# First expert layer: all experts on all tokens, or the two chosen experts per token in 23 sorted slots

## The chip, the core and the metric

One core of a Trainium2 chip runs the whole program. The core has a matrix engine (PE, with its weight loads listed apart as PEld), a vector engine (DVE), an activation engine (ACT), GpSimd (POOL) and a queue engine that only issues transfers (SP), and 16 DMA engines between its on-chip memory (SBUF) and the device memory. The engines run their own instruction streams and meet by semaphores. The metric is the time of one execution in device microseconds (us), as a median of several.

## The reference

The program is a network over 1250 tokens of 1024 features: a graph convolution, a layer of four experts, a second graph layer with eight relations, and a layer of eight experts, each behind a layer norm and added to its input. The change is in the first expert layer, which computes, with `x` the normalised tokens:

```python
# E = 4 experts, K = 2 chosen, 1024 -> 512 -> 1024
logits = xf @ wr + br
topk_vals, topk_idx = jax.lax.top_k(logits, K)
gates = jax.nn.softmax(topk_vals, axis=-1)
h = gelu(einsum('nd,edh->enh', xf, w1) + b1)
y = einsum('enh,ehd->end', h, w2) + b2
c = einsum('eh,ehd->ed', gelu(b1), w2) + b2      # what an expert gives for a zero token
c_sum = c.sum(axis=0)
out = einsum('nk,nkd->nd', gates, y_sel - c_sel + c_sum)   # *_sel: the token's two experts
x = x + out
```

So only two of the four experts' outputs enter a token's result; `y - c` is `(gelu(..) - gelu(b1)) @ w2`, and `c_sum` is one row added to every token. All of it is fp32.

## The kernel before

The 1250 tokens are ten tiles of 128 rows (the last has 98), held in SBUF as `X`. The order of the work is written out by hand, engine by engine: each engine's program is one straight list with loops, and `wait_ge` on counted semaphores orders the engines among each other. In order of time the program normalises and encodes the tokens, sums the edges of the first graph layer over 184 slots (to 510 us), multiplies by the decoder (L823), normalises (LN2: statistics on DVE, rows by `normalise`, transposition of each row tile on PE at L725, copies to `xh` on ACT), multiplies by the routing weights (L834), picks the two best experts on DVE and works out `gates`, runs the first expert layer, normalises again (LN3), runs 16 relation units (8 relations, two halves of columns each: L912 to L914), root and gate products with the sums over the edges, and last the second expert layer (LN4, routing at L1004, a sort of the tokens by expert on DVE with two small PE products at L1014 to L1019, and 18 slots of 128 sorted tokens, gathered by POOL at L678 and scattered at L683).

A fast matrix product in this kernel is made of three: a fp32 number is split into a high part in a reduced format (fp32r) and a low part, and high by high, low by high and high by low are summed. The splitting is done by ACT (`piece_h`: high part by a copy) and DVE (`piece_l`, L1584: the rest). A product that is not split (L823, L1004) takes fp32 operands as they are; each such matmul leaves two records in the trace.

The first expert layer goes over all four experts with all ten tiles. Each expert takes three groups of tiles (3, 4 and 3 of them), and for each group its weights are loaded again by SP into `raw` (2 MB for w1, two 1 MB loads for w2) and split again into `wh` and `wl`. In a group PE makes the hidden layer transposed (L860 to L862, weights stationary, 384 or 512 tokens moving), ACT applies the gelu with the bias, DVE takes off gelu(b1) and splits the result into `hh` and `hl`, PE makes the output rows (L878 to L880), and DVE adds them to `X` with the token's gate for that expert (0 where it was not chosen):

```python
v.scalar_tensor_tensor(X[:, m:m + 1, cols], v_bank[...], gates[:, m, e], X[:, m:m + 1, cols], ALU.mult, ALU.add)
```

An unused row of the last tile carries the sum of gelu(b1) @ w2 along; two products spread it with b2 to all partitions (`sel_sum`, L890, L891), and DVE adds it to each tile before the statistics of LN3 (`finish`). After the last group come the standard deviation of all ten tiles at once on ACT, `normalise(3, ..., split=True)` with the transposes of all tiles, and then the relation units (`split_unit`), which write their products to `y_dram` from ACT.

Of the kernel before, what the change touches and what calls it, by code (L numbers as in the profile page):

```python
# [21 lines left out]
F32 = mybir.dt.float32  # L22
# [8 lines left out]
P = 128  # L31
# [31 lines left out]
E0 = 4  # L63
HID = 512
# [8 lines left out]
MOEG = [(7, 3), (0, 4), (4, 3)]  # L73
MOE_POS = [0, 3, 7]
SUMROW = LAST

# [7 lines left out]
SPLIT_Y = 2 * E0 * len(MOEG)  # L84
# [15 lines left out]
A_UP = A_LIN + NT  # L100
A_Y = A_UP + E0 * KH * len(MOEG)
# [4 lines left out]
V_DOWN = V_ROUTE + len(TOKG) + 1  # L106
V_ROOT = V_DOWN + E0 * 2 * NT
# [10 lines left out]

RAW_Y = 16 * 3 * E0 * len(MOEG)
FREE_Y = 13 * E0 * len(MOEG)  # L120
# [10 lines left out]
def build(nc, a, out):  # L131
    ctx = ExitStack()
    with ctx:
# [14 lines left out]
        gate0_dram = dram("gate0_rows", (NPAD, D))  # L148
        xn_dram = dram("xn_rows", (NPAD, D))
# [25 lines left out]
        xh = place("xh", "xt", [P, KD, NPAD], F32R)  # L175
        xl = place("xl", "u", [P, KD, NPAD], F32R)
# [5 lines left out]

        hh = place("hh", "xn", [P, KH, HALF], F32R)
        hl = place("hl", "os", [P, KH, HALF], F32R)
        h_raw = place("h_raw", "os", [P, KH, HALF])
# [52 lines left out]
        sel_sum = place("sel_sum", "sel", [P, P])  # L238
        pad_mask = sb("pad_mask", [P, 3])
# [27 lines left out]
        b_up = sb("b_up", [P, E0 * KH])  # L267
        g_up = sb("g_up", [P, E0 * KH])
        g_up2 = sb("g_up2", [P, E0 * KH])
        b2_rows = place("b2_rows", "b2", [E0, D])  # L270
        w_route = sb("w_route", [P, KD, E0])
        route_h = sb("route_h", [P, KD, E0], F32R)
        route_l = sb("route_l", [P, KD, E0], F32R)
# [8 lines left out]
        gates = sb("gates", [P, NT, E0])  # L282
# [64 lines left out]
        (w_in,), (tok_rows_in,) = sems(2, "w_in"), sems(4, "tok_rows_in")  # L347
        tok_b1_in, tok_b2_in, tok_x_in, tok_w1_in, tok_w2_in = sems(2, "tok_b1_in", "tok_b2_in", "tok_x_in", "tok_w1_in", "tok_w2_in")
# [9 lines left out]
        (y_in,) = sems(RING1, "y_in")  # L358
        (gate0_out,) = sems(2, "gate0_out")
        (unit_in,) = sems(2, "unit_in")  # L360
        (gate_in,) = sems(4, "gate_in")
# [21 lines left out]
        agg_ready, agg_t_ready = sem("agg_ready"), sem("agg_t_ready")  # L383
        gelu_b_ready, hidden_ready = sem("gelu_b_ready"), sem("hidden_ready")
        sum_col_ready, hidden_h_ready = sem("sum_col_ready"), sem("hidden_h_ready")
        exp_in, exp_ready = sem("exp_in"), sem("exp_ready")
# [7 lines left out]
        route_parts_ready = sem("route_parts_ready")  # L394
# [12 lines left out]
        def rows_of(m):  # L407
            return P if m < NT - 1 else LAST

# [6 lines left out]
        def _(sp):  # L416
# [22 lines left out]
            for dst, src in (  # L439
                (b_enc[:], a["b_enc"]), (b_up[:], a["b_up"]), (b2_rows[:], a["L0_ffn_b2"]),  # L440
# [18 lines left out]

            sp.wait_ge(slot_summed, RING0 + SLOTS)  # L460
            with sp.Fori(0, E0) as e:
                for g in range(len(MOEG)):
                    i = len(MOEG) * e + g

                    sp.wait_ge(wl_ready, 16 * i + 1)
                    src = a["L0_ffn_w1"][bass.ds(e, 1), :, :].rearrange("e (k p) n -> p (e k) n", p=P)
                    sp.dma_start(raw[:], src).then_inc(raw_in, 16)
                    sp.wait_ge(wl_ready, 16 * i + 9)
                    for h in range(2):
                        src = a["L0_ffn_w2"][bass.ds(e, 1), :, h * HALF:(h + 1) * HALF].rearrange("e (k p) n -> p (e k) n", p=P)  # L470
                        sp.dma_start(raw[:, h * KH:(h + 1) * KH, :], src).then_inc(raw_in, 16)
# [6 lines left out]
            sp.wait_ge(wl_ready, 8 * SPLIT_Y + 1)  # L478
            relation(0, 0)

            sp.wait_ge(stats_ready, 3)
            sp.dma_start(x3_dram.rearrange("(m p) d -> p m d", p=P), X[:]).then_inc(x3_stored, 16)
            sp.wait_ge(wl_ready, 8 * SPLIT_Y + 9)
            relation(0, 1)
            with sp.Fori(1, REL) as r:
# [32 lines left out]
            for h in range(2):  # L518
                for j in range(2):
                    rows = slice(4 * j * P, 4 * (j + 1) * P)  # L520
                    sp.dma_start(gate_raw[h][:, 4 * j:4 * j + 4, :], wide(top[h][rows, :])).then_inc(gate_in[2 * h + j], 16)
# [54 lines left out]
            sp.wait_ge(xn_stored, 16 * NT)  # L576
# [21 lines left out]
        def _(pool):  # L598
# [36 lines left out]

            pool.wait_ge(inv_stored, 16)
# [37 lines left out]
            pool.wait_ge(xn_stored, 16 * NT)  # L674
# [14 lines left out]
            for s in range(TSLOTS):  # L689
# [7 lines left out]
                pool.wait_ge(tok_x_in[s % 2], 16 * (s // 2 + 1))  # L697
# [11 lines left out]
        def _(pe):  # L709
# [18 lines left out]
            def t_slot(n):  # L728
                return n % 2

# [79 lines left out]

            pe.wait_ge(agg_ready, 1)
# [15 lines left out]
            def route(q, products, n, rows):  # L827


                for g, (lo, cnt) in enumerate(TOKG):  # L830
                    pe.wait_ge(v_read, q + g - 1)
                    for k in range(KD):
                        for i, (weights, xT) in enumerate(products):
                            last = mm(v_bank[(q + g) % 2][0:n, 0:cnt], weights[:, k, :], xT[:, k, lo:lo + cnt],  # L834
# [58 lines left out]
            with pe.Fori(0, E0 - 1) as e:  # L893
                expert(e)
# [1063 lines left out]
```

## Time and profile before

| | us |
|---|---|
| median of 3 runs | 2952.43 (2949.90 to 2956.50) |
| the execution that was profiled | 2949.92 |
| its span in the trace | 2948.1 |
| PE busy | 2699.1, 92% of the span |
| DVE busy | 1438.8, 49% |
| ACT busy | 770.8, 26% |
| POOL busy | 753.1, 26% |

The profile is of one execution; times in the trace count from the span's start. A row of a timeline gives the start, the duration, the engine, the line of the kernel and the operation, and in brackets how long the engine was idle before and what it waited for; consecutive equal instructions are joined (x8). Busy time of PE includes the overlap of matmuls that follow each other, so the spacing of the starts tells how fast they go through.

### The profile page before, as it was taken

How to read it: one execution, taken by the hardware profiler on the slowest of the kernel's cores; microseconds unless marked ns; L12 is line 12 of the kernel's file. 1: busy time of each engine (PE TensorE's matmuls, PEld its weight loads, DVE VectorE, ACT ScalarE, POOL GpSimd, SP SyncE). 2: the span in 40 equal slices, each digit the busy share in tenths (PEclk: the TensorE clock that was granted, in tenths of full speed). 3: DMA queues.
4: the chain of work that ended last, by engine and by line, in shares of the span. 5: the costliest groups of instructions: out<-in, count | busy, mean ns of one | idle time of the engine just before them, and what ended most of it. 6: DMA issues, size and time to landing. Idle time of an engine off the chain costs nothing. (4 is left out here: it accounts for less than half of the span.)

```text
span 2948.1 us, 32102 instructions
## 1 busy us (share of the span) xinstructions
PE 2699.1 (92%) x11118; PEld 2015.5 (68%) x11118; DVE 1438.8 (49%) x2405; ACT 770.8 (26%) x1257; POOL 753.1 (26%) x738
## 2 busy tenths in 40 slices
PE   5996988979999997999999999999999997985997
PEld 3552333458888775888888888887777775854776
DVE  8875666554555465010010010103888887856654
ACT  2001222032333322121121121212444444123332
POOL 1226664000000001554510000012554542002443
PEclk9998999979999997999999999999999998996999
DMA  3016665003333323222232222233777876455873
GB/s 135 1 64 176 183 177 152 10 29 115 114 114 107 121 78 123 76 86 96 79 103 78 77 105 78 75 121 126 248 217 249 263 241 237 129 196 202 294 266 146
DMA packets 170263, 404.17 MB, mean 137 GB/s; under 512 B 25200, under 2 KB 25968, under 8 KB 170168
## 3 DMA queue, kind: packets, MB, share of 16 engines
q0 software_dynamic: 56384, 168.89, 18.6%
q1 hardware_dynamic: 86568, 184.20, 17.9%
q10 hardware_dynamic: 27216, 49.86, 4.6%
q8 instruction: 55, 0.90, 0.1%
q14 instruction: 40, 0.33, 0.0%
HBM read 331.94 MB, written 75.25 MB: 138 GB/s over the span
## 5 line engine op out<-in xcount | busy, mean ns | idle before, releaser
L1584 DVE TENSOR_TENSOR wl<-raw,wh 128x512 fp32r<-128x512 f32 x328 | 205.8, 687 | 801.2 <-ACT wh L1082 655.9
L912 PE MATMUL pair<-wh,xh 128*128 128x512 f32 x1280 | 498.8, 390 | 1.7 <-DVE xl L1333 1.7
L913 PE MATMUL pair<-wh,xl 128*128 128x512 f32 x1280 | 498.6, 390 | 0.0
L914 PE MATMUL pair<-wl,xh 128*128 128x512 f32 x1280 | 498.5, 389 | 0.0
L668 POOL DMA_INDIRECT rows_y<-y_rows,l_row x184 | 221.9, 1206 | 308.9 <-PE pair L938 159.6
L1082 ACT ACTIVATE OS<-pair 128x512 f32<-128x512 f32 x170 | 101.4, 596 | 743.6 <-PE pair L914 640.9
L912 PEld LDWEIGHTS pair<-wh,xh 128*128 128x128 f32 x1280 | 240.7, 188 | 52.1 <-issue 2.1
L913 PEld LDWEIGHTS pair<-wh,xl 128*128 128x128 f32 x1280 | 240.7, 188 | 50.1
L914 PEld LDWEIGHTS pair<-wl,xh 128*128 128x128 f32 x1280 | 240.7, 188 | 50.0
L1082 ACT ACTIVATE high_y<-rows_y,l_inv 128x1024 fp32r<-128x1024 f32 x154 | 176.6, 1151 | 253.2 <-DMA rows_y<-y_rows,l_row 241.9
L1082 ACT ACTIVATE wh<-raw 128x512 fp32r<-128x512 f32 x328 | 193.2, 626 | 184.7 <-PE pair L880 162.0
L1680 DVE SCALAR_TENSOR_TENSOR low_y<-rows_y,l_inv,high_y 128x1024 fp32r<-128x1024 f32 x154 | 196.7, 1282 | 85.5 <-ACT high_y L1082 84.6
L631 POOL DMA_INDIRECT XT<-h_rows,l_src x184 | 174.5, 948 | 111.2 <-issue 47.3
L808 PE MATMUL pair<-XT,XN 128*128 128x504 f32 x368 | 199.7, 679 | 0.0
L644 POOL DMA_INDIRECT inv_ring<-inv_count,at_ring x184 | 178.5, 970 | 71.0 <-issue 52.7
L640 POOL COPY at_ring<-l_inv_at 128x8 int32 x23 | 5.4, 235 | 677.1 <-PE pair L914 666.7
L1503 DVE TENSOR_TENSOR U<-pair,U 128x512 f32 x184 | 126.9, 690 | 92.8 <-PE pair L808 33.2
L860 PE MATMUL pair<-xh,wh 128*128 128x384 f32 (+1 forms) x384 | 138.4, 360 | 10.0 <-DVE wl L1584 10.0
L956 PE MATMUL pair<-wh,xh 128*128 128x512 f32 x320 | 137.3, 429 | 1.2 <-ACT OS L1082 1.2
L878 PE MATMUL pair<-wh,hh 128*128 128x512 f32 x320 | 125.9, 394 | 12.5 <-DVE hl L1620 10.8
L861 PE MATMUL pair<-xl,wh 128*128 128x384 f32 (+1 forms) x384 | 137.2, 357 | 0.0
L862 PE MATMUL pair<-xh,wl 128*128 128x384 f32 (+1 forms) x384 | 137.1, 357 | 0.0
(280 smaller groups left out, 4609.0 us busy)
## 6 DMA issues: line engine op xcount, KB each, us to landing
y_rows<-OS ACTq DMA_DIRECT2D x160, 256.0 KB
raw<-in_L_gnn_weight SPq DMA_DIRECT2D x16, 2048.0 KB, 8.6
raw<-in_L_ffn_w SPq DMA_DIRECT2D x12, 2048.0 KB, 8.7
raw<-in_L_ffn_w SPq DMA_DIRECT2D x24, 1024.0 KB, 6.2
tok_raw<-in_L_ffn_w SPq DMA_DIRECT2D x8, 2048.0 KB, 13.7
tok_raw<-in_L_ffn_w SPq DMA_DIRECT2D x16, 1024.0 KB, 16.0
U<-in_L_ffn_b SPq DMA_DIRECT2D x18, 512.0 KB
x_rows<-X SPq DMA_DIRECT2D x1, 5120.0 KB, 15.3
```

The costliest lines, as they stand in the source:

```text
L631: pool.indirect_dma_start(rows_h2[:, s % RING0, :], None, h2_dram, bass.IndirectOffsetOnAxis(ap=l_src[:, s:s + 1], axis=0)).then_inc(rows_ ...
L644: pool.indirect_dma_start(inv_ring[:, k:k + 1], None, inv_rows, bass.IndirectOffsetOnAxis(ap=at_ring[:, 0, k:k + 1], axis=0)).then_inc(inv ...
L668: pool.indirect_dma_start(rows_y[s % RING1][:], None, y_rows, bass.IndirectOffsetOnAxis(ap=l_row8[:, s:s + 1], axis=0)).then_inc(y_in[s % ...
L808: mm(sum_bank[s % 4][:, 0:EMBC], hot[:, s % RING, :], rows_h2[:, s % RING0, 0:EMBC], start=True, stop=True).then_inc(slot_summed, 1)
L860: mm(o, wh[:, k, part], xh[:, k, cols], start=(k == 0), stop=False)
L912: mm(o, xh[:, k, cols], wh[:, k, :], start=(k == 0), stop=False)
L913: mm(o, xl[:, k, cols], wh[:, k, :], start=False, stop=False)
L914: last = mm(o, xh[:, k, cols], wl[:, k, :], start=False, stop=(k == KD - 1))
L956: mm(o, xh[:, k, cols], wh[:, k, :], start=(k == 0), stop=False)
L1082: return nc.scalar.activation(dst, src, func, **kw)
L1584: v.tensor_tensor(wl[:, k, :], raw[:, k, :], wh[:, k, :].bitcast(F32), ALU.subtract).then_inc(wl_ready, 1)
L1680: v.scalar_tensor_tensor(low_y[s % RING1][:], rows_y[s % RING1][:], l_inv[:, s:s + 1], high_y[n % 3][:].bitcast(F32), ALU.mult, ALU.subtra ...
```

## The change

The layer computes only the chosen experts. After routing, DVE builds 2 x 1250 pairs of token and choice (20 columns of 128) and four extra pairs of a zero token, one for each expert, whose outputs are those of gelu(b1) alone. It sorts the pairs by expert into 23 slots of 128 such that a slot has one expert (`ESLOTS`), with two small products and 20 further ones on PE, and so gets for each slot the list of rows to gather, the rows to scatter to and the expert. The normalised rows are stored to `xn_dram` by SP (10 transfers) while they are transposed. The fp32 weights of all four experts lie in SBUF at once (`exp_w`, over the regions of `XT`, `U`, `W` and `raw`), loaded by SP from before the decoder product on as the regions come free. For a slot, POOL gathers 128 rows, PE transposes them (8), ACT copies them, PE multiplies by w1 without splitting (8 matmuls of 128x512), DVE adds the bias, ACT applies the gelu, DVE takes off gelu(b1) (the rows of bias and of gelu(b1) come by one 512 KB broadcast on SP per slot), PE transposes the result (4), ACT copies, PE multiplies by w2 (8 matmuls), DVE copies to `exp_out`, and POOL scatters that to `pair_dram`. Which expert's weights a matmul reads is decided by a register, loaded once per slot. Outputs of the four extra pairs, read back as `c_rows`, give the row `csum_rows`; POOL adds it to `X`, and DVE adds a tile's two rows of pairs with its gates. LN3 is done tile by tile, and the first relation unit is interleaved with it, one tile behind.

Smaller edits that go with it: gelu(b1) is made and turned into rows on PE and ACT between the aggregation and the decoder product; the routing product of LN2 is not split and is interleaved with the transposes; the mask of the last tile comes ahead of its statistics; `xh` and `xl` lie tile by tile; relation 0's first weights are loaded in slot 11 and split in slot 22; the store of `X` for later comes after the load for the second unit.

```diff
@@ SP
-            with sp.Fori(0, E0) as e:
-                for g in range(len(MOEG)):
...
-                    sp.dma_start(raw[:], src).then_inc(raw_in, 16)
...
+            for m in range(NT):
+                sp.wait_ge(xn_ready, NT + m + 1)
+                sp.dma_start(xn_dram[m * P:(m + 1) * P, :], ln2_rows[:, m, :]).then_inc(xn_stored, 16)
...
+            for s in range(ESLOTS):
+                e = sp.value_load(exp_of[0:1, s:s + 1], min_val=0, max_val=E0 - 1)
+                if s >= 1:
+                    sp.wait_ge(exp_hm_ready, s)
+                bias_rows(e)
...
+            sp.wait_ge(exp_x_full, 2 * ESLOTS)
+            sp.dma_start(b2_rows[:], a["L0_ffn_b2"]).then_inc(c_in, 16)
+            sp.wait_ge(exp_put_done, 16 * ESLOTS)
+            sp.dma_start(c_rows[:], pair_dram[N_NODES:N_NODES + E0, 0, :]).then_inc(c_in, 16)
+            for m in range(NT):
+                if m >= 4:
+                    sp.wait_ge(x3_tile_ready, m - 3)
+                rows = slice(m * P, m * P + rows_of(m))
+                for k, dst in enumerate((pair0, pair1)):
+                    sp.dma_start(dst[0:rows_of(m), m, :], pair_dram[rows, k, :]).then_inc(parts_in[m % 4], 16)
@@ POOL
+            for s in range(ESLOTS):
+                if s + 2 < ESLOTS:
+                    pool.wait_ge(exp_x_full, 2 * s + 2)
+                    gather_expert(s + 2)
+                if s >= 2:
+                    put_expert(s - 2)
...
+            pool.wait_ge(csum_kept, 1)
+            for m in range(NT):
+                pool.tensor_tensor(X[:, m, :], X[:, m, :], csum_rows[:], ALU.add).then_inc(csum_added, 1)
@@ PE
+            pe.wait_ge(gelu_b_ready, 1)
...
+            def expert_up(s):
+                pe.reg_load([exp_regs[s % 2]], exp_at[0:1, s:s + 1])
+                at = exp_index[s % 2] = pe.snap(exp_regs[s % 2], min_val=0, max_val=E0 - 1)
...
+                for k in range(KD):
+                    last = mm(up_bank[0][:], exp_xT[:, k, :], exp_w[:, bass.ds(at, 1), 0, k, :].rearrange("p o n -> p (o n)"),
+                              start=(k == 0), stop=(k == KD - 1))
...
+            for s in range(ESLOTS):
+                expert_up(s)
+                if s + 1 < ESLOTS:
+                    expert_rows(s + 1)
+                if s >= 1:
+                    expert_down(s - 1)
+                expert_hidden(s)
+            expert_down(ESLOTS - 1)
...
+            transpose_x3(0)
+            for m in range(NT):
+                if m + 1 < NT:
+                    transpose_x3(m + 1)
...
+                    mm(o, xh[:, m, k, :], wh[:, k, :], start=(k == 0), stop=False)
@@ DVE
+            for s in range(ESLOTS):
...
+                v.tensor_tensor(exp_h[:], up_bank[0][:], exp_bg[:, 0, :], ALU.add).then_inc(exp_h_ready, 1)
+                dve.wait_ge(exp_gelu_ready, s + 1)
+                v.scalar_tensor_tensor(exp_h[:], exp_bg[:, 1, :], exp_keep[:, s:s + 1], exp_h[:], ALU.mult, ALU.add).then_inc(exp_hm_ready, 1)
+                if s >= 1:
+                    keep_out(s - 1)
...
+            for m in range(NT):
+                rows = slice(0, rows_of(m))
+                dve.wait_ge(csum_added, m + 1)
+                dve.wait_ge(*pair_here(m))
+                for k, pair in enumerate((pair0, pair1)):
+                    link(v.scalar_tensor_tensor(X[rows, m, :], pair[rows, m, :], gsm[rows, 3 + k, m:m + 1], X[rows, m, :], ALU.mult, ALU.add))
+                ln_stats(m).then_inc(x3_tile_ready, 1)
```

On PE, at the start of a hidden layer, the kernel before has a run of three split products for each block of 128 features (`wh`, `wl` the split weights, `xh`, `xl` the split tokens):

```order
L858 ISA [waits a_read]
L860 MATMUL pair<-xh,wh 128x384 [waits wl_ready]
L861 MATMUL pair<-xl,wh 128x384
L862 MATMUL pair<-xh,wl 128x384
L858 REGISTER_ALU
L860 MATMUL pair<-xh,wh 128x384 [waits wl_ready]
```

In the changed kernel's list (with its own line numbers) every product by `exp_w` has a register instruction ahead of it, and a slot begins with the load of the register from `exp_at`. This piece goes from the last output product of one slot (L1037) over the transposes of a hidden layer (L1027) to the first hidden products of the third slot (L1017):

```order
L1037 ISA
L1037 MATMUL pair<-exp_w,exp_hT 128x512
L1027 MATMUL pair<-ident,exp_h 128x128 [waits exp_hT_ready,exp_hm_ready]
L1027 MATMUL pair<-ident,exp_h 128x128 x3
L1009 TENSOR_LOAD exp_at
L1017 ISA [waits exp_xT_ready,exp_h_ready,exp_w_in2]
L1017 MATMUL pair<-exp_w,exp_xT 128x512
L1017 ISA
L1017 MATMUL pair<-exp_w,exp_xT 128x512
L1017 ISA
L1017 MATMUL pair<-exp_w,exp_xT 128x512
```

Three matmuls per block became one, with a register instruction before each and a load before each slot; the transposes of the next slot's rows (L1004 there) stand between the hidden and the output products.

On DVE, behind the layer, the kernel before normalises `X` with one list of ten rows of tiles, between them the low parts of the transposed tile before:

```order
L1349 TENSOR_SCALAR XN<-X,mv,rstd 128x1024 [waits dve_step]
L1349 TENSOR_SCALAR XN<-X,mv,rstd 128x1024
L1333 TENSOR_TENSOR xl<-pair,xh 128x4x128 [waits xh_ready] x2
L1349 TENSOR_SCALAR XN<-X,mv,rstd 128x1024 [waits t_full]
L1333 TENSOR_TENSOR xl<-pair,xh 128x4x128 [waits xh_ready] x2
```

In the changed kernel DVE has this for the second tile: the two additions of pair rows, of which the first waits for POOL (`csum_added`) and for the transfer of the rows, the statistics, the low parts of the tile before, and the scale and shift for ACT:

```order
L1840 SCALAR_TENSOR_TENSOR X<-pair_58,gsm,X 128x1024 [waits parts_in1,csum_added]
L1840 SCALAR_TENSOR_TENSOR X<-pair_59,gsm,X 128x1024 [waits dve_step]
L1527 BN_STATS stats<-X 128x6 [waits dve_step]
L1527 BN_STATS stats<-X 128x6
L1529 BN_AGGR mv<-stats 128x2 [waits dve_step]
L1534 TENSOR_TENSOR xl<-pair,xh 128x512 [waits xh_ready] x2
L1845 RECIPROCAL rstd<-std 128x1 [waits std3_ready]
L1846 SCALAR_TENSOR_TENSOR nmr<-mv,rstd 128x1 [waits dve_step]
```

The sums into `X` moved from the expert loop to behind it, and the normalising of the rows moved from DVE to ACT.

## Rows read from the trace of the kernel before

**Rows 1.** The page, busy time of an engine, its share of the span, instructions.

```profile
PE 2699.1 (92%) x11118; PEld 2015.5 (68%) x11118; DVE 1438.8 (49%) x2405; ACT 770.8 (26%) x1257; POOL 753.1 (26%) x738
```

**Rows 2.** Windows: busy time of the engines, granted PE clock, DMA share, GB/s.

```profile
585.00:617.00 32.00, 19.66 (x81) 15.02 (x80) 24.80 (x39) 12.96 (x22) 0.00 (x0) 0.57 0.00 0
660.00:1114.00 454.00, 437.36 (x2035) 371.98 (x2033) 245.31 (x409) 142.37 (x236) 0.00 (x0) 0.99 0.31 107
```

**Rows 3.** Timeline of PE, from the layer's first product to the second relation unit.

```profile
642.34 0.69 PE L860 MATMUL pair<-xh,wh 128*128 128x384 f32 x1 [8.41 <-DVE wl L1584]
...
1113.77 0.39 PE L880 MATMUL pair<-wl,hh 128*128 128x512 f32 x1
...
1152.59 0.79 PE L912 MATMUL pair<-wh,xh 128*128 128x512 f32 x1 [1.72 <-DVE xl L1333]
...
1208.85 0.39 PE L912 MATMUL pair<-wh,xh 128*128 128x512 f32 x1
1209.08 0.39 PE L913 MATMUL pair<-wh,xl 128*128 128x512 f32 x1
```

**Rows 4.** Timeline of PE at the end of the decoder product.

```profile
571.33 13.90 PE L823 MATMUL pair<-W,U 128*128 128x512 f32 x32
590.34 1.97 PE L725 MATMUL pair<-ident,XN 128*128 128x128 f32 x8 [5.12 <-DVE XN L1349]
```

**Rows 5.** PE grouped by line and shape: busy, mean ns, idle before.

```profile
L823 PE MATMUL pair<-W,U 128*128 128x512 f32 x160 | 70.3, 593 | 1.0 <-ACT U L1082 1.0
```

**Rows 6.** ACT and DVE grouped by line and shape.

```profile
L1143 ACT ACT_TABLE_LOAD x1 | 1.3, 1283 | 0.0
L1680 DVE SCALAR_TENSOR_TENSOR low_y<-rows_y,l_inv,high_y 128x1024 fp32r<-128x1024 f32 x154 | 196.7, 1282 | 85.5 <-ACT high_y L1082 84.6
```

**Rows 7.** Timeline of PE ahead of the second expert layer: routing, sorting, first slot.

```profile
2648.59 3.62 PE L1004 MATMUL pair<-XT,w_route 128*8 128x256 f32 x16 [0.74 <-ACT XT L1082]
...
2667.94 2.31 PE L1019 MATMUL pair<-tok_perm_val,tok_perm_lane 128*128 128x18 f32 x10 [8.00 <-DVE tok_perm_val L1836]
2681.03 1.94 PE L1028 MATMUL pair<-ident,tok_rows 128*128 128x128 f32 x8 [10.78 <-DMA tok_rows<-xn_rows,tok_list]
2684.38 0.80 PE L1037 MATMUL pair<-tok_w1h,tok_xh 128*128 128x512 f32 x1 [1.41 <-DVE tok_xl L1861]
```

**Rows 8.** Timelines of DVE and of SP's queue in the same stage.

```profile
2618.85 5.87 DVE L1349 TENSOR_SCALAR W<-X,mv,rstd 128x1024 f32<-128x1024 f32 x8
...
2664.34 0.17 DVE L1823 TENSOR_TENSOR slot_new<-slot_exp 128x17 int32<-128x17 int32 x1
...
2666.02 1.48 DVE L1834 TENSOR_TENSOR tok_perm_lane<-iota_free,tok_lane 128x1280 fp32r<-128x1280 f32 x1
...
2666.28 0.39 SPq L546 DMA_DIRECT2D tok_raw<-in_L_ffn_w  x1
```

**Rows 9.** Timeline of POOL: the first gather of rows, the last scatter (span ends 2948.1).

```profile
2672.30 0.94 POOL L678 DMA_INDIRECT tok_rows<-xn_rows,tok_list  x1 [200.77 <-DVEq L1845]
...
2940.75 0.98 POOL L683 DMA_INDIRECT out<-tok_out,tok_put  x1 [5.23 <-DVE tok_out L1899]
```

**Rows 10.** DMA issues: count, KB each, median us from issue to landing.

```profile
x_tile<-x_rows SPq DMA_DIRECT2D x10, 512.0 KB, 4.2
...
XN<-list_rows SPq DMA_DIRECT2D x1, 184.0 KB, 2.3
```

**Rows 11.** Timeline of PE: the four products for the constant row.

```profile
1022.06 1.12 PE L890 MATMUL pair<-X,sel_sum 128*128 128x512 f32 x2 [2.46 <-DVE X L1631]
...
1027.02 2.07 PE L891 MATMUL pair<-b_rows,ones 4*128 4x512 f32 x2
```

**Rows 12.** Timelines of DVE and POOL: eight subtractions with and without POOL's addition beside.

```profile
2695.18 7.04 DVE L1883 TENSOR_TENSOR tok_w2l<-tok_raw,tok_w2h 128x512 fp32r<-128x512 f32 x8
2698.56 2.51 POOL L698 TENSOR_TENSOR tok_x<-tok_x,U 128x1024 f32<-128x1024 f32 x1 [4.19 <-DMA tok_x<-x_rows,tok_list]
...
2719.06 4.89 DVE L1883 TENSOR_TENSOR tok_w2l<-tok_raw,tok_w2h 128x512 fp32r<-128x512 f32 x8
```

More of the change, by code:

```diff
@@ L63 @@
 E0 = 4
+TOP0 = 2
+PT = TOP0 * NT
 HID = 512
@@ L825, in _ @@
                         last.then_inc(v_full, 1)
-            def route(q, products, n, rows):
-                for g, (lo, cnt) in enumerate(TOKG):
[L831 to L834, printed above, removed]
-                                      start=(k + i == 0), stop=(k == KD - 1 and i == len(products) - 1))
-                    last.then_inc(v_full, 1)
-                pe.wait_ge(v_read, q + len(TOKG))
-                for m in range(NT):
-                    last = nc.tensor.transpose(v_bank[(q + len(TOKG)) % 2][:, m * 8:m * 8 + n], rows[0:n, m * P:(m + 1) * P], ident[0:n, 0:n])
-                last.then_inc(v_full, 1)
@@ new lines, in _ @@
+            q = V_ROUTE + len(TOKG)
+            pe.wait_ge(v_read, q)
+            for m in range(NT):
+                last = nc.tensor.transpose(v_bank[q % 2][:, m * 8:m * 8 + E0], score_rows[0:E0, m * P:(m + 1) * P], ident[0:E0, 0:E0])
+            last.then_inc(v_full, 1)
+            pe.wait_ge(counts_ready, 2)
+            pe.wait_ge(v_read, V_PRE0 - 1)
+            b = v_bank[V_PRE0 % 2]
+            mm(b[:, 0:E0], before[:], pre[:, 1, 0:E0], start=True, stop=True)
+            mm(b[:, 16:16 + E0], ones[:], pre[:, 1, 0:E0], start=True, stop=True).then_inc(v_full, 1)
@@ L917, in split_unit @@
                     last.then_inc(full, 1)
-            with pe.Fori(0, REL) as r:
+            split_unit(SPLIT_Y + 1, [a_bank[(A_Y + j) % 2] for j in range(2)], a_full, a_read, A_Y + NT)
+            with pe.Fori(1, REL) as r:
                 for h in range(2):
@@ L1121, in _ @@
             act.dma_start(inv_dram.rearrange("(m p) r -> p m r", p=P), count[:]).then_inc(inv_stored, 16)
+            act.wait_ge(consts_in, 16 * 7)
+            nc.scalar.activation(bg_up[:, 1, :], bg_up[:, 0, :], ACT.Gelu).then_inc(gelu_b_ready, 1)
+            act.wait_ge(bg_t_full, 1)
+            copy(bg_rows[:], a_bank[0][0:2 * E0 * KH, 0:P]).then_inc(bg_kept, 1)
+            act.wait_ge(bg_kept, 1)
+            act.dma_start(bg_dram, bg_rows[:]).then_inc(bg_stored, 16)
             for m in range(NT):
@@ L1647, in _, with keep_out @@
-            with dve.Fori(0, E0 - 1) as e:
-                expert(e)
-            expert(E0 - 1, final=True)
-            normalise(3, T_LN3, split=True)
+            def keep_out(s):
+                for h in range(2):
+                    if h == 0 and s >= 1:
+                        dve.wait_ge(exp_put_done, 16 * s)
+                    dve.wait_ge(exp_down_full, 2 * s + h + 1)
+                    v.tensor_copy(exp_out[:, h * HALF:(h + 1) * HALF], down_bank[h][:]).then_inc(exp_out_ready, 1)
```

606 lines of the change are left out of this document (360 added, 246 removed).

## Prediction

> **What bounds the kernel now.** I read the page first: PE is busy for 92% of the span and no other engine for more than half [rows 1]. A share over the whole program does not yet say it of the stage that changes, so I went to the windows next: in the body of the expert layer PE is busy 437.36 of 454 us at a granted clock of 0.99, and DMA has a share of 0.31 [rows 2]. The layer is bound by PE's own work; less of that is time won, unless something else becomes slower than PE. Around the layer it is otherwise: in the LN2 stretch (585 to 617) PE is busy 20 of 32 us, at 0.57 of its clock, and DVE 25 [rows 2]. There PE waits for rows, and what counts is the length of chains.
>
> The timeline gives the borders [rows 3, 4]. Decoder products end at 585.2, the first hidden product starts at 642.3, the last output product at 1113.8 (ending at 1114.0), the first relation unit at 1152.6 and the second at 1208.85. So before: 57.1 us from decoder to layer, 471.7 in the layer, 38.6 for LN3, 56.2 for the first unit: 623.6 in all, and that stretch I rebuild. Everything behind it (relations from the second unit on, sums, second layer) keeps its code, and I take it as unchanged.
>
> **Price of a matmul.** In the second relation unit fp32r matmuls of 512 columns start 0.23 apart [rows 3], so a split product costs 0.68. The product that is not split is there as L823: 32 records take 13.90, hence (13.90 - 0.59) / 31 = 0.43 between records [rows 4, 5], and with two records to a matmul 0.86. A matmul thus gets dearer by a quarter, but only half of the expert rows (plus padding) are computed: 23 slots of 16 matmuls are 368 x 0.858 = 316 us.
>
> **Change, part 1: gelu(b1) ahead of the decoder (+3.3).** The decoder's transposes now queue on PE behind a wait for ACT: one transfer issue of 0.4, a table load of 1.28 [rows 6], the activation, one small transpose, a copy of 0.6 and one more issue, about 3.3 in series. Nothing hides it, since the aggregation has ended and the decoder has not begun.
>
> **Part 2: decoder to first hidden product (57.1 to 70.5).** Until the first transpose it is 5.1 now (590.3 - 585.2 [rows 4]); the mask ahead of the last statistics adds 0.8, making 6.0. Transposes interleaved with an unsplit routing product are what the second layer has: from its first rows at 2618.9, with the first transposes 0.9 later, to the end of the routing product at 2652.2 [rows 7, 8], 32.4; there ACT also issues ten stores, which SP does here, so I take 30.9. Sort and list: second layer, from 2652.2 to the list 0.4 ahead of the gather at 2672.3 [rows 9], 19.7; here the one-hot matrix is 128x2560 and not 1280 (+1.5 [rows 8]), PE sums 20 small products and not 10 (+2.3 [rows 7]), against two interjected splits that are not here (-1.2) and 4 experts in the place of 8 (-0.3): 22.0. Gather to first transposes: 2681.0 - 2672.3 = 8.7 [rows 7, 9], and 0.4 for the wait: 9.1. Transposes and copies to the first product: 2.5 (1.94 in the row, and a copy). Sum 6.0 + 30.9 + 22.0 + 9.1 + 2.5 = 70.5.
>
> **Part 3: the slots (471.7 to 356).** A slot is 16 x 0.858 and 12 transposes at 0.108 (1.94 for eight at half clock in [rows 7], halved and without the last one's tail), 15.03. The register load has no row on PE. From below it is 0: the load stands behind the output products in PE's list, and the list can run ahead as its waits are old. From above it is what SP takes: 2666.28 - 2664.51 = 1.77 from DVE's result to the first transfer, over two such loads, 0.88 each [rows 8]. I take 0.3, nearer to 0, as in the old layer register instructions stand after every third matmul and PE is still busy 96%: 15.33. First hidden product 9.2 (half clock at first, as in the second layer), 3.2 of wait for bias, table load and gelu; 22 x 15.33 = 337.3, less 0.9 for the last slot's missing transposes, 0.9 for its copy, and its output products 6.9: 356.6, taken as 356.
>
> What must stay under 15.3: bias, gelu and subtraction are 2.4, beside 7.8 of transposes and output products. The broadcast of bias rows is 512 KB, 4.2 by the load of the same size [rows 10], with 7.4 to spare. `exp_out` has one buffer: copies 1.4, POOL's wake 0.84 and issue 0.98, then the landing, which in the last scatter is at most 2948.1 - 2941.7 = 6.4 [rows 9]; some 9.6. Ten MB of weights need about 40 us from 621 on, and later experts are needed late. If one of these covers goes, each microsecond above 15.3 costs 23.
>
> **Part 4: from the last output product to the second unit (94.8 to 113).** Last copies 0.95, POOL's wake and issue 1.8, landing 5.3 (the 6.4 less the program's end), rereading four rows 2.7 (between 2.3 for 184 KB [rows 10] and 4.2), the constant row's four products 6.9 (1022.06 to 1029.0, half clock [rows 11]), copy 1.3, POOL's addition 2.5 [rows 12]; then on DVE two additions of 1.28 [rows 6] and 1.5 of statistics, scale 0.5: 27 us. Second tile ready for transposing 7.0 later (two additions, statistics, low parts, scale, rows), its transposes and copy 2.5: the first unit starts at 36.5, where it was 38.6. From here a tile is 24 x 0.227 + 0.95 of transposes = 6.4 on PE, and ten of them take 64.1 where the unit alone took 56.2. That is 100.6, and it would be PE's pace: DVE has 2.56 of additions and 3.3 of the rest (four 128x512 at about 0.65 and small ones), 5.9.
>
> It is not the whole, as POOL adds the constant row to ten tiles in this same time, 2.5 each. In the second layer eight subtractions with both operands in SBUF take 4.89, and 7.04 when a POOL addition of 2.51 falls among them [rows 12]: DVE lost 2.15, nearly the whole addition. So POOL's addition and DVE's pair additions take turns: a tile would need 1.28 + 2.5 + 1.28, then 3.3 beside another addition of POOL, and 1.7 for the end of the next, 10.1 in all, in which POOL does 2.7. Its nine remaining additions last 3.4 tiles, at 10.1 - 6.4 = 3.7 each: +12.7, so 113. The Trainium skill says the same of this pair, and more strictly (SBUF — State Buffer, "Who interferes with whom"): a VectorE instruction with two SBUF inputs contends with a GpSimd instruction that reads SBUF, and whichever issued first has the shared ports for its whole length. By this rule the tail is 113, without it 100.6; the trace's 2.15 of 2.51 agrees with the rule.
>
> **Sum.** 3.3 + 70.5 + 356 + 113 = 542.8 against 623.6: 80.8 less. On the profiled execution, 2949.92, that is 2869; the median of the runs lies 2.5 above that execution, so the median to expect is **2872**.
>
> **Rivals.**
> *The other side: weights addressed by a register cost PE its preparation.* Each of the 368 products has a register instruction before it, and an unsplit matmul has two weight loads. If loads and instruction came to stand in front of each record and not beside the one before, a record would take its own 0.59 [rows 5] and not 0.43, a product 0.32 more: 368 x 0.32 = 118, and 2990. The point from which it decides is 80.8 / 368 = 0.22 a product. For it: no row of before has a matmul whose moving operand is addressed so. Against it: register instructions stood between the old layer's matmuls, at 96% busy. I give 0.09, for times above 2946.
>
> *The slots are bound by a chain.* If the scatter lands in 14 and not 6 us, because gather, broadcast and scatter (1.5 MB a slot) share the DMA engines, the single `exp_out` makes a slot 17: 23 x 1.7 = 39, and 2911. The DMA share of 0.31 in the old layer [rows 2], with 107 GB/s that the new one about keeps, speaks against it. 0.18, together with a register load at the upper bound (23 x 0.58 = 13, 2885) and a sort that is longer by 10 to 20.
>
> *No turns between POOL and DVE.* Then the tail is 100.6 and the time 2859; with register loads at nothing (-7) 2852. It is part of the likely case's range.
>
> *The change gives more.* If PE needs less than 0.43 a record in this shape, or the interleaved unit hides its start: below 2842. 0.05.
>
> **Numbers.** The forecast case (slots at 15 to 15.9, tail 100 to 120, list stage 65 to 80) has 0.68, at 2872, its own range 2850 to 2895. Chains 0.18 (2895 to 2946), the other side 0.09, more gain 0.05. With the lower end 2842 and the upper end 2925, about 0.05 below and 0.13 above are left out. Changes of 0.2%, some 6 us, are about what this kernel's runs can tell from none. So faster 0.90 (the forecast, the greater gain, the chains), same 0.02 and slower 0.08 (both from the register case).
>
> **What would show it.** Unsplit hidden and output products 0.43 apart by record, with a gap of under 0.88 before each slot's first; hidden products of slot 0 starting about 16.7 after where 642.3 stood (3.3 + 70.5 - 57.1), near 659; slots 15.3 apart with PE at over 95%; the last output product near 1015; POOL's first addition of the constant row some 21 behind it, and pair additions on DVE next to POOL's that take up to 3.8 and not 1.28; the second unit near 1128. I am wrong if products come more than 0.22 later than 0.86, if POOL's scatter or SP's broadcast is what the slots wait for, or if the stages behind the second unit change their length.

## The result and the profile after

The changed kernel takes 2852.85 us (median of 8 runs, 2850.59 to 2858.82) against 2954.26 for the kernel before in the same sessions: a ratio of 0.966, 95% interval 0.965 to 0.967, some 101 us less. The forecast was 2872 in a range of 2842 to 2925, 81 less. The direction held, and so did the main mechanism (PE's products); the gain was undersized by 20 us. The step on the turns of POOL and DVE put their price in the wrong place, and the chain of transfers ahead of them was priced too high.

Windows of the changed kernel, cut at the borders that the prediction uses (columns as in [rows 2]): decoder's end to the first hidden product, the slots, last output product to the first relation unit, and the interleaved unit.

```profile
588.31:655.67 67.36, 37.62 (x170) 22.71 (x171) 28.52 (x118) 13.88 (x26) 2.49 (x3) 0.74 0.79 288
655.67:1006.76 351.09, 348.85 (x1004) 167.96 (x1004) 69.04 (x99) 54.85 (x99) 41.77 (x43) 0.99 0.31 100
1006.76:1045.85 39.09, 10.79 (x25) 5.69 (x25) 23.02 (x18) 7.04 (x9) 26.31 (x11) 0.53 0.47 162
1045.85:1110.12 64.27, 63.91 (x306) 53.18 (x305) 49.71 (x80) 30.57 (x50) 36.54 (x36) 0.97 0.60 213
```

The layer is still PE's: 348.85 busy of 351.09 us, where the body before had 437.36 of 454 [rows 2], and the DMA share is again 0.31. The PE timeline shows the pace of a slot (x16 are eight unsplit products, two records each):

```profile
574.41 13.90 PE L955 MATMUL pair<-W,U 128*128 128x512 f32 x32
...
655.67 9.74 PE L1017 MATMUL pair<-exp_w,exp_xT 128*128 x16 [0.88 <-ACT exp_xT L1264]
...
683.55 7.03 PE L1017 MATMUL pair<-exp_w,exp_xT 128*128 x16
690.42 1.04 PE L1004 MATMUL pair<-ident,exp_rows 128*128 128x128 f32 x8
691.29 7.03 PE L1037 MATMUL pair<-exp_w,exp_hT 128*128 x16
698.16 0.60 PE L1027 MATMUL pair<-ident,exp_h 128*128 128x128 f32 x4
698.60 1.88 PE L1017 MATMUL pair<-exp_w,exp_xT 128*128 x4
...
999.63 7.13 PE L1037 MATMUL pair<-exp_w,exp_hT 128*128 x16 [0.77 <-ACT exp_hT L1264]
1012.17 2.07 PE L1057 MATMUL pair<-c_rows,ones 4*128 4x512 f32 x2 [5.41 <-DMA c_rows<-pair_rows]
...
1033.12 1.97 PE L851 MATMUL pair<-ident,XN 128*128 128x128 f32 x8 [13.76 <-ACT XN L1384]
1044.22 1.97 PE L851 MATMUL pair<-ident,XN 128*128 128x128 f32 x8 [9.14 <-ACT XN L1384]
1045.85 0.78 PE L1077 MATMUL pair<-wh,xh 128*128 128x512 f32 x1
...
1110.12 0.39 PE L1094 MATMUL pair<-wh,xh 128*128 128x512 f32 x1
```

A slot is 698.60 - 683.55 = 15.05 us, with no gap at its start, so the register load and the register instructions add nothing that can be seen. By the two timelines, before [rows 3, 4] and after: 57.1 became 67.4, 471.7 became 351.1, 94.8 became 103.4 (39.1 and 64.3). From the second unit to the end both take the same, 2948.1 - 1208.85 = 1739.3 and 2849.5 - 1110.12 = 1739.4, so the whole difference of the two traces lies in the part that was rebuilt, or ahead of it.

Behind the last output product the chain of waits (start, duration, what) goes over the scatter, the rereading, the constant row, POOL and DVE:

```profile
1008.26 2.07 DMA pair_rows<-exp_out,exp_put
...
1010.35 1.78 DMA c_rows<-pair_rows
...
1020.51 11.21 POOL X L759 x4
1031.71 3.39 DVE X L1840
```

The scatter's 2.07 us run from its issue at 1008.26 and contain that issue. One reason why they are short is that the last slot wrote no row. These are the transfers of a full slot (699.80 to 703.80 us) and of the last one (1008.20 to 1010.40 us):

```profile
DMA packets 144, 0.52 MB, mean 131 GB/s; under 512 B 16, under 2 KB 16, under 8 KB 144
...
DMA packets 145, 0.01 MB, mean 4 GB/s; under 512 B 144, under 2 KB 144, under 8 KB 144
```

A full slot has 128 packets that are not under 512 B, one for each row, and lands in 3.4 us; the last slot has none of these but one packet of instructions. The 23 slots have room for every possible split of the pairs over the experts, and with these tokens the last slot is padding only: PE works for it as for the others, and nothing of it is used.

And this is what DVE and POOL do there; each DVE row is the two pair additions of one tile (tiles 0 to 3), POOL's row its ten additions:

```profile
1022.88 6.62 DVE L1840 SCALAR_TENSOR_TENSOR X<-pair,gsm,X 128x1024 f32<-128x1024 f32 x2 [15.39 <-POOL X L759]
...
1031.70 6.67 DVE L1840 SCALAR_TENSOR_TENSOR X<-pair,gsm,X 128x1024 f32<-128x1024 f32 x2
...
1042.82 6.77 DVE L1840 SCALAR_TENSOR_TENSOR X<-pair,gsm,X 128x1024 f32<-128x1024 f32 x2
...
1052.49 2.60 DVE L1840 SCALAR_TENSOR_TENSOR X<-pair,gsm,X 128x1024 f32<-128x1024 f32 x2
```

```profile
1020.51 28.00 POOL L759 TENSOR_TENSOR X<-X,csum_rows 128x1024 f32<-128x1024 f32 x10 [11.28 <-ACT csum_rows L1264]
```

Two pair additions take 6.6 to 6.8 us for as long as POOL adds, and 2.60 once it has done (1048.5).

### The profile page after: what moved, and what is told of

Same layout as the page of the kernel before. It is cut to its first block, busy times and chain, and to the rows that moved or that the text cites. A ratio compares the mean times of both kernels' runs of the same rounds, so it can differ in the third digit from the quotient of the medians.

```text
span 2849.5 us, 29154 instructions
## 1 busy us (share of the span) xinstructions
PE 2595.9 (91%) x10019; PEld 1793.3 (63%) x10019; DVE 1284.4 (45%) x2138; ACT 689.8 (24%) x1127; POOL 844.1 (30%) x794
## 4 chain that ended last, share of the span: by engine, by line
PE 81%; DVE 7%; DMA 4%; issue 4%; ACT 2%; another core or an unknown queue 1%; POOL 1%; DVEq 1%; SPq 0%; ACTq 0%; POOLq 0%
PE pair L1095 10%; PE pair L1094 10%; PE pair L1096 10%; PE pair L1017 6%; PE pair L1037 6%; PE pair L937 4%; PE pair L879 3%; PE pair L955 2%; PE pair L1138 2%; PE pair L1140 2%; PE pair L1139 2%; PE pair L1118 2%; PE pair L1121 2%; PE pair L901 2%; PE pair L919 2%
## 5 line engine op out<-in xcount | busy, mean ns | idle before, releaser
L1094 PE MATMUL pair<-wh,xh 128*128 128x512 f32 x1200 | 466.8, 389 | 0.0
L1095 PE MATMUL pair<-wh,xl 128*128 128x512 f32 x1200 | 466.8, 389 | 0.0
L1096 PE MATMUL pair<-wl,xh 128*128 128x512 f32 x1200 | 466.8, 389 | 0.0
L1814 DVE TENSOR_TENSOR wl<-raw,wh 128x512 fp32r<-128x512 f32 x136 | 84.0, 686 | 747.1 <-ACT wh L1264 648.9
L1094 PEld LDWEIGHTS pair<-wh,xh 128*128 128x128 f32 x1200 | 225.3, 188 | 46.8
L1096 PEld LDWEIGHTS pair<-wl,xh 128*128 128x128 f32 x1200 | 225.3, 188 | 46.7
L1095 PEld LDWEIGHTS pair<-wh,xl 128*128 128x128 f32 x1200 | 225.3, 188 | 46.6
L1017 PE MATMUL pair<-exp_w,exp_xT 128*128 x368 | 164.5, 601 | 0.9 <-ACT exp_xT L1264 0.9
L1037 PE MATMUL pair<-exp_w,exp_hT 128*128 x368 | 161.8, 593 | 0.8 <-ACT exp_hT L1264 0.8
L1138 PE MATMUL pair<-wh,xh 128*128 128x512 f32 x320 | 137.6, 430 | 1.9 <-ACT OS L1264 1.2
L1118 PE MATMUL pair<-high_y,hot 128*128 128x512 f32 x308 | 100.8, 409 | 32.7 <-DVE low_y L1877 32.6
L1139 PE MATMUL pair<-wh,xl 128*128 128x512 f32 x320 | 126.1, 394 | 0.0
L1140 PE MATMUL pair<-wl,xh 128*128 128x512 f32 x320 | 126.1, 394 | 0.0
```

The costliest lines, as they stand in the source:

```text
L1017: last = mm(up_bank[0][:], exp_xT[:, k, :], exp_w[:, bass.ds(at, 1), 0, k, :].rearrange("p o n -> p (o n)"), start=(k == 0), stop=(k == KD ...
L1037: last = mm(down_bank[h][:], exp_hT[:, k, :], exp_w[:, bass.ds(exp_index[s % 2], 1), 1, h * KH + k, :].rearrange("p o n -> p (o n)"), star ...
L1094: mm(o, xh[:, m, k, :], wh[:, k, :], start=(k == 0), stop=False)
L1095: mm(o, xl[:, m, k, :], wh[:, k, :], start=False, stop=False)
L1096: last = mm(o, xh[:, m, k, :], wl[:, k, :], start=False, stop=(k == KD - 1))
L1138: mm(o, xh[:, m, k, :], wh[:, k, :], start=(k == 0), stop=False)
```

## The experiments

Theory: the layer is PE's and gains what the products gain; register addressing is free beside a product of 0.86 us; the chains of a slot lie far below 15 us; the tail is lengthened by turns of POOL and DVE. Rivals: registers cost, slots are near another bound, the pair additions are slow in themselves. All times below are medians unless a single run is named; the changed kernel has 2852.85. The aggregation ahead of the edits has the same instructions in all kernels, but its last product ended anywhere between 500.3 and 509.9 us in these traces, so single runs are compared stage by stage.

**The row's addition left out.**

```diff
-            for m in range(NT):
-                pool.tensor_tensor(X[:, m, :], X[:, m, :], csum_rows[:], ALU.add).then_inc(csum_added, 1)
+            pool.sem_inc(csum_added, NT)
```

> The ten additions of the constant row on POOL are left out (the result lacks that row); everything that leads up to them stays, and the waits behind them are released at once. Theory (POOL and DVE take turns for the second SBUF operand): the first three tiles' pair additions on DVE, 6.6 to 6.8 us for two in the changed kernel, fall to 2.6, and the first product of the interleaved unit starts some 12 us earlier behind the last output product (27 and not 39 us: 2.4 of the first addition, two times 4.0, and 1.5 of the small DVE operation); the rest of the unit keeps 6.34 us a tile, so about 2841. Rival (the pair additions are slow for the transfers that write SBUF beside them, or in themselves): they stay at 6.6, and only POOL's first addition of 2.4 us is saved, about 2850.

Measured 2837.89. DVE's rows (two pair additions of tiles 0 and 1) and PE's first product of the unit:

```profile
1018.36 2.61 DVE L1839 SCALAR_TENSOR_TENSOR X<-pair,gsm,X 128x1024 f32<-128x1024 f32 x2 [13.26 <-POOLq L758]
...
1023.17 2.61 DVE L1839 SCALAR_TENSOR_TENSOR X<-pair,gsm,X 128x1024 f32<-128x1024 f32 x2
```

```profile
1031.71 0.78 PE L1076 MATMUL pair<-wh,xh 128*128 128x512 f32 x1
```

The pair additions take 2.61, and the stretch from the last output product to the unit is 1031.71 - 1004.38 = 27.3 and not 39.1. The unit then takes 62.7 (64.3 before the edit). So POOL's additions cost 11.8 us of waiting ahead of the unit, of which 2.4 are its first addition itself, and 1.6 within it. The rival falls.

**The row added by DVE instead.**

```diff
-                dve.wait_ge(csum_added, m + 1)
+                if m == 0:
+                    dve.wait_ge(csum_ready, 2)
+                link(v.tensor_tensor(X[:, m, :], X[:, m, :], pairs[3][:], ALU.add))
```

> The constant row is added on DVE, out of PSUM, as a first addition for each tile (1.3 us), and neither copied by ACT nor added by POOL. Theory (turns with POOL were what delayed the first tiles; DVE has 5.9 us of work a tile beside PE's 6.34): the first product of the unit comes about 10 us earlier behind the last output product (29 and not 39), but a tile then takes DVE 7.2 us, which becomes the pace: the second unit starts 5 to 6 us earlier, 2847. Rival (the pair additions are slow in themselves): they stay at 6.6 for two, and a tile takes over 10 us: slower than 2853 by 25 or more.

Measured 2843.31, ratio 0.963 (0.961 to 0.965). The first product comes 28.5 us behind the last output product, as expected, with pair additions at 2.61. The expected loss of pace was smaller: DVE's tiles are 6.75 us apart and not 7.2, and the unit takes 64.8 us, 0.5 more than in the changed kernel. So the second unit starts 10 us earlier behind the last output product (93.3 and not 103.4), where 5 to 6 were expected. That DVE is ahead of PE at the start would explain why the 0.4 a tile (6.75 against PE's 6.34) hardly shows; no run shows it.

**Gelu of the biases earlier.**

```diff
-            act.wait_ge(inv_ready, 1)
...
             act.wait_ge(consts_in, 16 * 7)
             nc.scalar.activation(bg_up[:, 1, :], bg_up[:, 0, :], ACT.Gelu).then_inc(gelu_b_ready, 1)
+            act.wait_ge(inv_ready, 1)
...
```

> The gelu of the biases stands ahead of ACT's wait for the end of the aggregation, and the copy and store of its transposed rows behind the copies that the decoder waits for; the small transposition on PE stays where it is. Theory (the chain of table load, gelu, transposition, copy and store holds up the decoder, and lets PE's clock fall): the time from the last aggregation product to the end of the decoder falls from 81.5 to about 76, as in the kernel before (75.7), so 5.5 us less, about 2847. Rival (the decoder waits for the counts that DVE makes at the same place): no more than 2 us, about 2851.

Measured 2849.78, ratio 0.965 (0.964 to 0.967), too near the changed kernel for the totals to tell. By the traces the stretch from the last aggregation product to the decoder's end is 77.8 (504.57 to 582.39) and not 81.5 (506.84 to 588.31): 3.65 less, two thirds of what was expected. Counted from DVE's last sum of the aggregation, which is what the decoder waits for, it was 74.6 in the kernel before, 79.1 in the changed one and 75.5 here; the block's price is thus 4.5, and my 81.5 against 75.7 had a part in it that is DVE's lag behind PE. What the changed kernel shows is ACT, then PE's small transposition, then the decoder's first transposes:

```profile
510.67 1.28 ACT L1305 ACT_TABLE_LOAD   x1 [7.17 <-DVE count L1725]
511.96 0.21 ACT L1305 ACTIVATE bg_up<-bg_up 128x16 f32<-128x16 f32 x1
```

```profile
512.23 0.40 PE L942 MATMUL pair<-ident,bg_up 128*32 128x128 f32 x1 [5.39 <-ACT bg_up L1305]
512.42 1.92 PE L851 MATMUL pair<-ident,U 128*128 128x128 f32 x8
514.17 8.82 PE L955 MATMUL pair<-W,U 128*128 128x512 f32 x16
```

In the kernel before, PE has at the same place:

```profile
510.73 1.09 PE L725 MATMUL pair<-ident,U 128*128 128x128 f32 x8 [1.19 <-DVEq L1523]
512.78 7.13 PE L823 MATMUL pair<-W,U 128*128 128x512 f32 x16 [0.95 <-ACT U L1082]
```

The transposes start 3.2 us behind DVE's last sum and not 0.1, so the chain cost 3.1, near my 3.3. The other 1.4 are PE's clock, which had fallen in the 5.39 us of waiting and which I did not count: it was 0.50 from 514 to 516 us, the lower level of 1.2 GHz, and 1.00 from 518 to 520; before it was 1.00 from 505 to 585. The eight transposes take 1.92 where before they took 1.09, and the decoder's first 16 records 8.82 where they took 7.13.

**The unit not interleaved.** All ten tiles are transposed first, and the unit's ten tiles of products follow; ACT's list goes the same way.

```diff
-            transpose_x3(0)
             for m in range(NT):
-                if m + 1 < NT:
-                    transpose_x3(m + 1)
+                transpose_x3(m)
+            for m in range(NT):
```

> The first relation unit is not interleaved with the layer norm: all ten tiles are transposed first, and then the unit runs. Theory (the gain of the tail comes from the unit's products lying in the time in which DVE makes the tiles): the transposes follow DVE's pace (three tiles at 11 us, the others at 5.5 to 7), end about 1100, and the unit then takes 56, so that the second unit starts near 1157 and not at 1110: 45 us more, 2898. Rival (the products slow the tiles as much as they are hidden): under 20 us more.

Measured 2895.25, ratio 0.980 (0.978 to 0.982). The second unit starts 143.6 us behind the last output product (1153.93 - 1010.30) and not 103.4: 40 more. PE's transposes come at DVE's pace, the first two 11.1 apart and the last ones 5.5:

```profile
1036.72 1.97 PE L851 MATMUL pair<-ident,XN 128*128 128x128 f32 x8 [13.76 <-ACT XN L1383]
1047.83 1.97 PE L851 MATMUL pair<-ident,XN 128*128 128x128 f32 x8 [9.14 <-ACT XN L1383]
...
1096.01 1.97 PE L851 MATMUL pair<-ident,XN 128*128 128x128 f32 x8 [3.54 <-ACT XN L1383]
```

So without this smaller edit the change would have given 58 us (2953.02 in those runs) and not 101.

**Eight register loads a slot.**

```diff
                 for k in range(KD):
+                    if k > 0:
+                        pe.reg_load([exp_regs[s % 2]], exp_at[0:1, s:s + 1])
+                        at = exp_index[s % 2] = pe.snap(exp_regs[s % 2], min_val=0, max_val=E0 - 1)
```

> The register with the expert's place is loaded again before each of the eight hidden products of a slot: 8 loads a slot in the place of 1, 161 more in all, with the same value. Theory (PE's list runs ahead, so that loads lie beside products of 0.86 us): slots stay at 15.05 us if a load takes less than a product, and the time at 2853, within 10 us. Rival (a load holds PE's list up until the products before it are through, or takes 0.88 us as on SP with nothing beside it): 161 times 0.3 to 0.88, 48 to 142 us more.

Measured 2856.44, and in the trace the slots take what they took with one load:

```profile
655.61:1006.55 350.94, 348.71 (x1004) 167.94 (x1004) 69.04 (x99) 54.86 (x99) 41.66 (x43) 0.99 0.30 100
```

161 more loads cost nothing that shows; the rival's 48 to 142 us are excluded. How long a load itself takes no row here shows, since it lies beside a product. The Trainium skill (DMA: Bandwidth & Descriptors, "Latency and other measured facts") gives `tensor_load` a floor of some 600 ns. That is below the 0.86 us of a product, so by this estimate a load would fit beside one, and the trace agrees: the slots did not grow.

**No registers at all** (each slot's expert a constant; some slots then read the wrong expert's weights).

```diff
-                pe.reg_load([exp_regs[s % 2]], exp_at[0:1, s:s + 1])
-                at = exp_index[s % 2] = pe.snap(exp_regs[s % 2], min_val=0, max_val=E0 - 1)
+                at = exp_index[s % 2] = E0 - 1 - s // 6
```

> The expert of a slot is a constant (six slots for each), with no register load and no register instruction in PE's list; which weights a slot reads is then wrong for some slots, the work is the same. Theory (register instructions lie beside products): slots stay at 15.05 us, the time within 5 us of 2853. Rival (each register instruction costs PE something, say 0.02): 368 x 0.02 = 7 us less or more than that.

One run: 2842.03, 11 less and outside the expected 5, but not where the edit is: the slots take 350.9 us (650.52 to 1001.39). The aggregation ended 3.3 earlier, the stretch behind the second unit is 4.1 shorter (perhaps since its tokens are other ones then; that is not shown), and the rest, some 2, is spread. In the slots the register instructions cost nothing.

**One pass a product.** Here the operands of the experts' products are declared in the reduced format, so that low parts are left out.

```diff
-        exp_w = place("exp_w", "xt", [P, E0, 2, 8, HALF])
+        exp_w = place("exp_w", "xt", [P, E0, 2, 8, HALF], F32R)
...
-        exp_xT = place("exp_xT", "os", [P, KD, P])
+        exp_xT = place("exp_xT", "os", [P, KD, P], F32R)
```

> The weights of the experts and the tokens and hidden values that meet them are read as fp32r, so that a product takes one pass of 0.227 us and not 0.86; the low parts are left out of these products, and everything else of a slot stays. PE then needs 16 x 0.227 + 1.3 = 4.9 us a slot, and the slot shows what comes next. Theory (the chains lie well under PE's 15.05 us): the slot falls to the chain of the broadcast of bias rows, which is issued when the slot before has taken off its gelu: register load and issue about 0.5, landing 4.9, addition, gelu and subtraction 2.4, about 7.7 to 8.5 us, so the slots take 180 to 195 us and not 351, and the time is near 2690. Rival (gather, broadcast and scatter share the DMA engines and bound a slot at 12 us or more): 276 us or more, 2778 or above.

One run: 2683.26. The slots take 186.1 us, in the middle of the expected 180 to 195, most of them 7.1 to 7.9 apart and some up to 9.9, and DVE's first operation of a slot waits for the broadcast. The window of the slots and DVE's longest waits (from 700 to 820 us: total, times, longest):

```profile
648.04:834.19 186.15, 143.24 (x636) 109.62 (x636) 65.45 (x99) 54.76 (x99) 41.83 (x43) 0.89 0.62 188
```

```profile
DVE exp_h L1826 <- DMA exp_bg<-bias_gelu_rows: 66.4, 15, 6.5
DVE exp_h L1828 <- ACT exp_h L1338: 10.4, 15, 0.7
DVE exp_out L1821 <- DMA pair_rows<-exp_out,exp_put: 2.6, 3, 1.8
```

The next bound lies at about half of a slot's time (8.1 us a slot on average), and by these waits it is the broadcast into the single buffer of bias rows; a second buffer was not tried. The scatter, which I had named in the rival, is waited for three times in fifteen slots. That rival's 12 us were not reached.

**Three edits together.** Gelu as above; the constant row by one product a half, with `c_rows` and the four biases as eight rows of one operand; DVE adds it to tiles 0 and 1, and POOL to the others, each released when the pair rows of two tiles before are in.

```diff
+            for m in range(2, NT):
+                pool.wait_ge(pair_summed, m - 1)
...
+                mm(o, ones[0:2 * E0, :], c_rows[:, cols], start=True, stop=True).then_inc(csum_ready, 1)
```

> Three edits: gelu of the biases as in gelu_early; the constant row from one product a half (the four rows and the four biases in one operand of eight rows) and not two; DVE adds it to the first two tiles, and POOL to the other eight, each released when DVE has added the pair rows of two tiles before, so that POOL's addition lies beside DVE's statistics and low parts. Theory: 3.6 less for the gelu, 3.4 less for two products at half clock, and the first product of the unit 9 to 10 us earlier behind the constant row, with the unit still at PE's 6.34 us a tile: 16 to 17 us less in all, 2836. Rival (POOL's additions meet DVE's pair additions all the same, or the released additions come too late): the unit goes at 7 to 9 us a tile, and 2845 to 2865.

Measured 2833.12 (2831.22 to 2837.20), ratio 0.960 (0.959 to 0.961), 3 below the expected 2836. POOL's second addition, and what DVE does from there:

```profile
1020.16 2.35 POOL L759 TENSOR_TENSOR X<-X,csum_rows 128x1024 f32<-128x1024 f32 x1 [3.93 <-DVEq L1851]
```

```profile
1020.17 1.29 DVE L1528 BATCH_NORM_STATS2 stats<-X 128x6 f32<-128x512 f32 x2
1021.50 0.21 DVE L1530 BATCH_NORM_AGGREGATE mv<-stats 128x2 f32<-128x12 f32 x1
1021.62 1.23 DVE L1535 TENSOR_TENSOR xl<-pair,xh 128x512 fp32r<-128x512 f32 x2
...
1023.04 2.60 DVE L1849 SCALAR_TENSOR_TENSOR X<-pair,gsm,X 128x1024 f32<-128x1024 f32 x2
```

POOL's 2.35 us end at 1022.5, ahead of the next pair additions, and neither engine is slowed: statistics (1.29), and a subtraction that has one operand in PSUM (1.23), run beside POOL at their usual time, and POOL's additions take 2.34 to 2.39 us each where in the changed kernel they took 2.33 to 3.35. The unit starts 25.7 us behind the last output product and takes 63.6.

**Both.** The edits of the last two together (the diffs above).

> The three edits of combined, and products of the experts in one pass of fp32r as in reduced (the low parts of tokens, hidden values and expert weights are left out). Theory (the edits touch stages that do not overlap): the 19.7 us that combined took off the changed kernel and the 170 us that reduced took off add up, 2663. Rival (with slots at 7.7 us, bound by the broadcast of bias rows, the last scatter or the loads for the first relation unit come late): the stretch from the last output product to the second unit, 89 us in combined, is 95 or more, and the time 2670 or above.

Measured 2670.53 (low parts left out as above), ratio 0.905 (0.903 to 0.906). The total is the rival's, but not by its cause: the stretch to the second unit that it named is 89.0 us, as in combined (89.2), and not 95 or more. To the first unit it is 25.9 us, where reduced has 39.1 and combined 25.7, so the edits do add up in their stages; reduced's one trace had an aggregation that ended 5.8 earlier (500.3 against 506.1).

## Why the prediction was right, and by how much it was off

| term | predicted | measured | shown by |
|---|---|---|---|
| gelu ahead of the decoder | +3.3 | +4.5 (79.1 - 74.6) | trace, gelu_early |
| decoder to first hidden product | 70.5 | 67.4 | windows |
| slots | 356 | 351.1 | windows, loads8, fixed_expert |
| last output product to second unit | 113 | 103.4 (39.1 + 64.3) | windows, no_row_add |

Against the predicted gain of 80.8 these make -1.2, +3.1, +4.9 and +9.6; with DVE's last sum of the aggregation 1.4 earlier in this trace than in that of before (509.2 against 510.6), 98.6, and the second unit starts 1208.85 - 1110.12 = 98.7 earlier. So the terms account for the difference of the two traces; why the sums ended 1.4 earlier stays open.

*Price of a matmul and slots.* Right: 0.43 a record, and 15.05 us a slot where 15.03 was worked out without a load. The 0.3 for the register load was wrong; nothing of it shows, which is the lower bound. The 22 steps from slot to slot are 6.1 shorter by it; the first products and the last ones took 0.6 more, and 0.6 had been rounded off, which leaves the 4.9. The other side fell as the profile of before had hinted: with no register instruction the slots last the same.

*Decoder to slots.* The chain to the transposes (5.9 for 6.0), the routing stretch (30.2 for 30.9) and the sort up to the gather's issue (22.1 for 22.0 and 0.4 of waiting) were right; the gather landed 2.4 faster than in the second layer, 6.3 us from issue to transposes (646.53 to 652.85) and not 8.7.

*The tail, turns.* The step that failed is the one that set POOL's turns into the pace of the unit ("a tile would need ... 10.1 in all, in which POOL does 2.7"). The turns are there: two pair additions take 4.0 us longer beside POOL, some 2.0 each. In kind this agrees with the rule that I cited from the Trainium skill (SBUF — State Buffer, "Who interferes with whom"). But POOL did four additions in one of DVE's tiles of 11.1 us and not 2.7, and all ten in 28.0. The unit's first product waits for two tiles, and by then POOL had been adding for 25.3 of the 28.0. Of the price, 9.4 us (11.8 less POOL's own first addition, by no_row_add) stand ahead of the unit and 1.6 in it, 11.0 in all, where 12.7 were forecast within the unit. After that the unit ran at PE's 6.34 us a tile.

*The tail, the rest.* Without the turns the tail is 92.4 (27.3 and 62.7 in no_row_add, and 2.4 for POOL's addition) and not 100.6; this is the larger part of the error. From the end of the last copy to the first product for the constant row (1007.48 to 1012.17) it took 4.7 us, and the forecast had 9.8: 1.8 for wake and issue, 5.3 for the landing, 2.7 for the rereading. I read the landing from the end of the program, and put the issue beside it, while the 2.07 contain the issue. Some 1.3 of the 5.1 are luck: a full last slot would by the other slots have landed in 3.4. The scatter at the end of the program, from which I read 6.4, wrote no row either (144 packets, all under 512 B). The second tile came 5.5 behind the first without POOL, where 7.0 was forecast, and the other differences are under 2 us each. The terms of the recorded sum up to the first tile also make 26.0, and not the 27 that stands there; so POOL's first addition, forecast "some 21" behind the last output product, came 13.75 behind it. Nearly all these errors went the same way as that of the turns.

The total, 2852.85, is the number that the prediction gave for its rival without turns and with free register loads, 2852. That is a coincidence: the turns cost 11.0 us, and a shorter chain made up for them.

*The gelu.* The chain was right (3.1 for 3.3), its consequence was not counted: PE's clock fell in the wait, and the decoder began at half of it, which is the other 1.4.

## What to carry to other kernels

In a layer that is bound by PE, count products and passes first; a register that picks resident weights cost nothing here, where a product takes 0.86 us. Where two engines add to the same tiles, place their work: an addition of GpSimd beside statistics or PSUM operands of VectorE cost neither engine anything here, and one beside two SBUF operands cost VectorE 2.0 us for each of its instructions. And look for a transfer's landing where something waits for it, not at the end of the program, and look at its bytes: a scatter of a padded slot can be empty.

## What was not expected of the hardware

A scatter of 128 rows of 4 KB landed in 3.4 us (the median of the 23), and one in which no row had a target took 2.07 all the same. 161 more register loads on PE, seven more in each slot, left no trace in 351 us. The last product of the same 184 aggregation slots ended between 500.3 and 509.9 us in the eleven traces.
